# A channel-attention layer: feature average by row-tile pairs, and maxima and diagonal ahead of variance and reciprocal

## The diff under test

The average of the features was eight matmuls for an item, one for each row tile, with a constant weight of ones and 64 moving columns, summed in PSUM. It becomes four matmuls with a pair of row tiles as the weight (128 x 128) and one moving column of ones; the result, one column of 128 sums, is copied to SBUF by VectorE and then multiplied as a broadcast weight with two stacked identities (`twice`), which adds the two halves and spreads the average over all partitions. In the steps in which both `b` and `f` are channel items, VectorE's order changes: `diag_B` moves in front of the variance, `fill` behind `shift_B`, and `x_F` behind `low_B`. No other order changes.

```diff
--- before.py
+++ after.py
@@ -113,6 +113,9 @@
         smb = sb("smb", [P, D])
         shift = sb("shift", [P, D])
         diag = sb("diag", [D, D])
+        pairsum = sb("pairsum", [P, 1])
+        onef = sb("onef", [P, 1])
+        twice = sb("twice", [P, D])
         hsum = sb("hsum", [P, 2])
         hm = sb("hm", [P, 2, D])
         z08 = sb("z08", [P, T])
@@ -153,6 +156,7 @@
         MEANS = P
         MAXIMA = P + D
         DEG = 2 * VQ
+        PAIRSUM = P + 2 * D
 
         def mask_bank(t):
             return acc[:, t % CH].bitcast(BF16).rearrange("p (j i) -> p j i", i=P)
@@ -161,7 +165,7 @@
             mask_nat mask_tr maskT_dve maskT_act acc_free deg_ps deg_sb deg1_sb base_sb base2_sb
             ln_sum ln_cent ln_sq ln_ss ln_var ln_rstd h_done tr_done hT_done pj_done s1_done hp_done s1bc_done hc_done
             ab_done e1_done ln1_done feat_done sc_done smb_done shift_done
-            smx_done mxt_done mcol_done diag_done mbc_done hm_done z08_done pre_done ex_done
+            smx_done mxt_done mcol_done diag_done pairsum_done twice_done mbc_done hm_done z08_done pre_done ex_done
             vq_done below_done c_done miss_done scm_done ee_done chE_done topcopy_done top_done rest_done low_done main_done
             diff_done den_done rden_done att_done filled_done pos_done en_done em1_done
             conv_done conv_relu_done osum_done ocent_done osq_done oss_done ovar_done orstd_done
@@ -254,6 +258,7 @@
             g.memset(onesb[:], 1.0)
             g.memset(mhalf[:], -0.5)
             g.memset(mone[:], -1.0)
+            g.memset(onef[:], 1.0)
             g.memset(smx[:], 0.0)
             g.memset(wext[0][:], 0.0)
             g.memset(wext[1][:], 0.0)
@@ -360,6 +365,7 @@
                 v.tensor_reduce(mcol[0:r], pj[0:r, 1, 0:P], AX_X, ALU.max).then_inc(S["mcol_done"], 1)
                 if b[0] == CHAN:
                     dve.wait_ge(S["mcol_done"], n)
+                    v.tensor_copy(pairsum[:], pj[:, 1, PAIRSUM:PAIRSUM + 1]).then_inc(S["pairsum_done"], 1)
                     v.tensor_scalar(diag[:], ident[0:D, 0:D], mcol[:], None, ALU.mult).then_inc(S["diag_done"], 1)
 
             def shift_B(b, par):
@@ -584,19 +590,19 @@
                 elif b and from_chan:
                     sum_A(a)
                     cent_A(a)
+                    diag_B(b)
                     diff_F(f, other)
-                    fill(f, other)
                     var_A(a)
                     rden_F(f, other)
-                    diag_B(b)
                     shift_B(b, other)
+                    fill(f, other)
                     hm_B(b, f, other)
                     att_F(f, other)
-                    x_F(f)
                     h_A(a, half)
                     top_B(b, other)
                     rest_B(b, other)
                     low_B(b, other)
+                    x_F(f)
                     feat_A(a, half)
                 else:
                     max_B(b, other)
@@ -709,6 +715,8 @@
             dve.wait_ge(S["base_sb"], 1)
             v.tensor_tensor(base[:], base[:], along(par_row(B_SELF)), ALU.add).then_inc(S["base2_sb"], 1)
             dve.wait_ge(S["base2_sb"], 1)
+            for k in range(2):
+                v.tensor_copy(twice[k * D:k * D + D], ident[k * D:k * D + D, k * D:k * D + D]).then_inc(S["twice_done"], 1)
             run(dve, step)
 
 
@@ -954,8 +962,10 @@
                 pe.wait_ge(S["smx_done"], avg_item(*b))
                 last = nc.tensor.transpose(pj[:, 1, 0:P], smx[:], ident[:])
                 if b[0] == CHAN:
-                    for t in range(T):
-                        last = mm(pj[:, 1, MEANS:MEANS + D], ones[:], feat[:, par, t], start=(t == 0), stop=(t == T - 1))
+                    for k in range(T // 2):
+                        last = mm(pj[:, 1, PAIRSUM:PAIRSUM + 1],
+                                  feat[:, par, 2 * k:2 * k + 2].rearrange("p t d -> p (t d)"), onef[:],
+                                  start=(k == 0), stop=(k == T // 2 - 1))
                 last.then_inc(S["mxt_done"], 1)
 
             def mbc_B(b, par):
@@ -964,7 +974,11 @@
                 if b[0] == CHAN:
 
                     pe.wait_ge(S["diag_done"], b[1] + 1)
-                    last = mm(pj[:, 1, MAXIMA:MAXIMA + D], ones[0:D], diag[:], start=True, stop=True)
+                    mm(pj[:, 1, MAXIMA:MAXIMA + D], ones[0:D], diag[:], start=True, stop=True)
+                    pe.wait_ge(S["pairsum_done"], b[1] + 1)
+                    if b[1] == 0:
+                        pe.wait_ge(S["twice_done"], 2)
+                    last = mm(pj[:, 1, MEANS:MEANS + D], pairsum[:].to_broadcast([P, P]), twice[:], start=True, stop=True)
                 else:
 
                     pe.wait_ge(S["mcol_done"], avg_item(*b))
```

## The computation

```python
h = jnp.maximum(_layernorm(x, axis=-1), 0.0)
x = x + _L2_gnn_ref(h, L2_gnn_w0, L2_gnn_b0, L2_gnn_wa, L2_gnn_ba, adj)

def _L2_gnn_ref(x, w0, b0, wa, ba, adj):
    feat = jax.nn.softplus(x * (INV_SQRT2 * w0[0, 0]) + b0[0])
    scores = feat * wa + ba
    mask = adj > 0
    logits = scores[:, None, :, :] * mask[None, :, :, None].astype(scores.dtype)
    logits = jnp.where(mask[None, :, :, None], logits, jnp.float32(-1000000000.0))
    attn = jax.nn.softmax(logits, axis=2)
    out = jnp.einsum('bijd,bjd->bid', attn, feat)
    return out
```

## Baseline

| | before |
|---|---|
| time, median of 3 runs | 540.59 us (538.61 to 540.71) |
| profiled execution: time, span | 537.88 us, 535.8 us |
| VectorE (DVE) busy | 467.2 us, 87% |
| TensorE (PE) busy | 453.9 us, 85% |
| ScalarE (ACT) busy | 366.3 us, 68% |
| GpSimd (POOL) busy | 79.3 us, 15% |
| mean granted clock of TensorE | 0.958 |
| chain that ended last | DVE 45%, ACT 22%, PE 22% |

### Its profile

The page is one execution under the profiler, slowest core; times in us unless marked ns, Lnnn a source line. Parts: engine busy times, 40 slices in busy tenths (PEclk is TensorE's granted clock), DMA queues, the critical chain, the costliest instruction groups (busy, mean ns, idle before and its releaser), DMA issues.

```text
span 535.8 us, 21922 instructions
## 1 busy us (share of the span) xinstructions
PE 453.9 (85%) x9940; PEld 424.1 (79%) x9940; DVE 467.2 (87%) x876; ACT 366.3 (68%) x867; POOL 79.3 (15%) x56
## 2 busy tenths in 40 slices
PE   1669999999989986885787988989979799999995
PEld 0459888988889876774687988989869688988885
DVE  3798999999987789898779999999698989999982
ACT  1655999999994654456654565663667689888962
POOL 2101101111011234222221001111101202222000
PEclk9978999999999999899798998989998899999998
DMA  7500000000000000000000000000000000000000
GB/s 252 225 2 4 3 4 2 4 3 4 2 4 2 4 2 2 2 3 1 1 3 1 1 3 1 3 1 1 2 1 4 2 23 22 4 24 22 23 32 33
DMA packets 3708, 9.88 MB, mean 18 GB/s; under 512 B 1056, under 2 KB 1056, under 8 KB 3104
## 3 DMA queue, kind: packets, MB, share of 16 engines
q1 hardware_dynamic: 2560, 4.26, 2.2%
q10 hardware_dynamic: 1056, 4.23, 2.1%
HBM read 6.39 MB, written 2.10 MB: 16 GB/s over the span
## 4 chain that ended last, share of the span: by engine, by line
DVE 45%; ACT 22%; PE 22%; issue 4%; POOL 0%; ACTq 0%
ACT below L788 11%; PE acc L998 6%; PE acc L1001 6%; DVE rden L480 5%; DVE hits L397 4%; DVE hits L405 3%; PE pj L940 3%; PE acc L1006 3%; DVE cent L311 3%; DVE low L450 3%; DVE lnsum L303 3%; DVE rest L442 3%; DVE var L318 2%; DVE smb L339 2%; DVE att L492 2%
## 5 line engine op out<-in xcount | busy, mean ns | idle before, releaser
L998 PE MATMUL acc<-top,hits 128*128 128x65 bf16 x1024 | 193.0, 195 | 15.1 <-DVE hits L405 15.1
L998 PE MATMUL acc<-rest,hits 128*128 128x65 bf16 x1024 | 192.9, 196 | 0.0
L1001 PE MATMUL acc<-low,hits 128*128 128x65 bf16 x1024 | 192.8, 194 | 0.0
L1001 PE MATMUL acc<-rest,hits 128*128 128x65 bf16 x1024 | 192.7, 195 | 0.0
L1001 PE MATMUL acc<-top,hits 128*128 128x65 bf16 x1024 | 192.6, 194 | 0.0
L998 PE MATMUL acc<-low,hits 128*128 128x65 bf16 x1024 | 192.5, 194 | 0.0
L1006 PE MATMUL acc<-top,maskT 128*128 128x64 bf16 (+1 forms) x1024 | 143.5, 210 | 8.2 <-DVE low L450 8.2
L1006 PE MATMUL acc<-rest,maskT 128*128 128x64 bf16 (+1 forms) x1024 | 143.2, 210 | 0.0
L1006 PE MATMUL acc<-low,maskT 128*128 128x64 bf16 (+1 forms) x1024 | 143.2, 209 | 0.0
L788 ACT ACTIVATE below<-s1bc,hp 128x1024 int8<-128x1024 f32 x128 | 143.2, 1148 | 0.1
L998 PEld LDWEIGHTS acc<-top,hits 128*128 128x128 fp8e4 x1024 | 101.3, 99 | 27.2 <-DVE hits L405 17.0
(11 more groups left out here) (144 smaller groups left out, 961.3 us busy)
## 6 DMA issues: line engine op xcount, KB each, us to landing
hits<-in_adj ACTq DMA_DIRECT2D x4, 1024.0 KB, 8.7
out_x<-x SPq DMA_DIRECT2D x8, 256.0 KB, 2.1
x<-in_x SPq DMA_DIRECT2D x1, 1536.0 KB, 14.7
x<-in_x SPq DMA_DIRECT2D x2, 256.0 KB, 3.0
acol<-in_L_gnn_a ACTq DMA_DIRECT2D x4, 0.2 KB, 2.6
wnat<-in_L_gnn_W ACTq DMA_DIRECT2D x2, 16.0 KB, 2.8
wconv<-in_L_gnn_W_self SPq DMA_DIRECT2D x2, 16.0 KB
wconv<-in_L_gnn_W_neigh SPq DMA_DIRECT2D x2, 16.0 KB
```

The costliest lines, as they stand in the source:

```text
L998: mm(acc[:, c, o:o + V], C[:, par, j, rowt], cuts[s_][:, j, 0:V], start=(j == 0 and s_ == 0), stop=False)
L1001: last = mm(acc[:, c, o + V:o + VQ], miss[:, par, j, rowt], cuts[s_][:, j, V:VQ], start=False, stop=(j == T - 1 and s_ == 2))
```

## Expected

The prediction took VectorE to set the pace in the channel layer, with `top` also needing ScalarE. Five steps adding 3.1 us and a sixth about 0.9 us sooner gave +2.2 us: 542.8 us, range 538.5 to 545.5.

## Timing with the edit

Slower: a run takes 1.0% more time than it did.

| | before | after |
|---|---|---|
| time, median | 539.67 us (538.61 to 540.71) | 545.41 us (543.42 to 546.26) |
| ratio to before | | 1.0101, 95% interval 1.0061 to 1.0141 |
| profiled span | 535.8 us | 540.9 us |
| mean granted clock of TensorE | 0.958 | 0.945 |

The kernel is 5.7 us (1.0%) slower. The traces are of single executions, 537.88 us before and 543.42 us after, each about 2 us under its median, so what the slower executions lose stands in no trace. The engines' sums hardly moved: the page after has VectorE at 467.8 us and TensorE at 454.0 us of busy time.

The account below looks back on a forecast made before the run.

Parts of the forecast that it names:

- First step: Channel layer: VectorE reaches `top` some 0.9 us sooner after the variance, but this becomes a wait for ScalarE's unshortened row.
- the other outcome that the prediction named: Channel steps: ScalarE's row starts earlier too, `top` doesn't wait; about 2.5 us saved, 538.1 us; chance of faster 0.13.
- Second step: Five channel steps: `x_F`, now behind `low`, is added to the cycle, about 0.62 us a step, 3.1 us more.
- Third step: Sixth step with the new order: ScalarE doesn't make the next channel item, and `h_A` comes about 0.9 us sooner.
- The sum, +2.2 us: Whole kernel: 3.1 us more in five steps and about 0.9 us sooner in the sixth, giving 542.8 us.
- The step that failed: Channel steps: the square hides maxima, diagonal and copy; the average takes about half of 1.90 us on TensorE, worth little.

## Afterwards

### Why the prediction was right in its direction and short in its size

The main cause: in the channel layer the new order exchanges one wait of VectorE of 0.52 us for two longer ones, 0.96 us for ScalarE ahead of `top` and, in four of six steps, 0.92 us for TensorE ahead of the maxima. (`top`, `rest` and `low` are the three parts that VectorE makes for TensorE's products, in this order.) The second wait comes from TensorE's clock, which in those four steps fell to half after a wait of 2.25 to 2.60 us for `low`, so that 48 matmuls took 4.50 us. From the start of `top` to the start of the next such a step takes 16.68 us in place of 15.34 us, and the kernel 545.4 us in place of 539.7 us. The forecast was 542.8 us, +2.2 us. That 545.4 us still lies inside the stated range, 0.1 us below its upper end, is luck: no term of the sum was for the clock.

- First step: VectorE reaches `top` 0.9 us sooner, but ScalarE's row behind the variance ends no sooner, so that turns into a wait. Right, and measured: the wait is 0.95 to 0.96 us in five steps, so the other outcome that the prediction named, ScalarE's row starting earlier too and 538.1 us, did not come. In the kernel before, ScalarE's square ended 0.03 us ahead of VectorE's need; a gain on VectorE alone had nowhere to go. With the changed kernel's exponential alone taken ahead of two other activations on ScalarE, the kernel took 540.3 us, within the noise of before, and a step 14.96 us; that edit also cut TensorE's wait for `low` to about 1.5 us, behind which the clock stayed up.
- Second step: `x_F` (the residual sum), now behind `low`, is added to the cycle, 0.62 us a step. Right as long as the clock stays up: with TensorE kept busy by extra matmuls that nothing reads, a step took 16.01 us, and 15.41 us with `x_F` put back as well. With `x_F` put back and nothing else, the time was 546.0 us, no better, because steps at half clock are held by a loop that `x_F` isn't in (up to 16.68 us either way), and the clock fell in two more places. So it is a cost of this step order, but undoing it alone doesn't cure it.
- Third step: in the sixth step, the last with the new order, `h_A` comes 0.9 us sooner. Right with the clock held. With the extra matmuls the distance from the fifth `top` to that `h` is 14.95 us against 15.32 us before, which is `x_F` of the fifth step added, 0.6 us, and about 1.0 us taken off.
- The sum, +2.2 us: with TensorE's clock held by extra matmuls the six distances, from `top` to `top` and the last to `h`, add up to 2.38 us more than before (95.38 against 93.00 us). So the forecast terms were right in size, and one term was missing.
- The step that failed: ScalarE's square of the centred input was to hide the maxima, the diagonal and the new copy, with TensorE's shorter average "worth little". TensorE's part was put at nothing, because it waits anyway. It was idle, and that was the trouble. Moved to the front of the step, the maxima wait for the first two products plus the average, and those two products come right behind TensorE's wait for `low`. The granted clock fell to 0.51 there, the level of 1.2 GHz, and the maxima waited 0.92 us in place of none. The missing term is 2.68 us, the difference between the six distances after (98.06 us) and with the extra matmuls (95.38 us).
- In the kernel before, TensorE idled as well, for the diagonal in mid-step. Behind two of the three waits of 1.92 to 1.96 us the clock fell too, as the line of one and its stretches show (the first ahead of the fall, the next two across it, the last at the two products that begin the next step):

```profile
326.18 0.43 PE L967 MATMUL pj<-diag,ones 64*128 64x64 f32 x2 [1.92 <-DVE diag L363]
```

```profile
326.00:326.60 0.60, 0.42 (x3) 1.00 0.00 0
326.60:327.50 0.90, 0.90 (x17) 0.90 0.00 0
327.50:328.50 1.00, 1.00 (x12) 0.50 0.00 0
```

```profile
333.40:336.10 2.70, 2.70 (x51) 1.00 0.00 0
```

  But behind that wait came products that VectorE didn't need at once, and the two products that begin the next step were at 1.00 again: behind the first, the distances with and without such a fall are all 15.32 to 15.36 us. The change moved the idle time to the place ahead of work that everything then waits for.
- Another account, that the new form of the average is the cost, falls as main cause, though the form isn't free. With the new form alone a step took 0.4 us more than before, in the wait ahead of the shift, and the kernel 543.1 us. With the new order alone the kernel took 546.8 us, and the six distances 101.46 us against 98.06 us with both, as eight matmuls in front of the maxima take longer than four.
- What stays open: how much of 5.7 us each part costs by itself can't be summed, since a step is the longer of two loops and the parts act on both. Nor was it tried to keep the clock up in the sixth step as well: in five of the six other kernels tried it fell there behind a wait of 3.12 to 3.94 us for `h`, and from that `h` to the next it was 15.0 us in place of 13.4 us. ScalarE's exponential was not moved in the kernel before by itself, so whether the old order with it is the fastest of all is not shown. Which of these waits the clock falls behind, and which not, stays open as well.

### What to carry to other kernels

Before work of one engine is moved ahead, look at what else its next consumer needs: here ScalarE's row ended 0.03 us ahead of the old need, so 0.9 us saved on VectorE turned into 0.96 us of waiting. Look as well at what the engine that now delivers earlier did just before. An idle TensorE may be at half speed when it is called, as in four of five steps here, and a fall of the clock in mid-step, ahead of products not needed at once, cost nothing here that the steps show, while the same fall ahead of the product that the loop hangs on cost 0.67 us a step. When a part is undone and the time doesn't move, read the distance from one instruction to its next instance, step by step: two loops of 16.0 and 16.7 us look like one in the total.

### What the runs showed of the hardware

TensorE's granted clock in these steps was either 1.00 or about half. After waits of 2.25 to 2.60 us for `low` it fell to about half in four of the five steps of the kernel after; after one of 2.54 us it didn't, and after waits of 1.19 to 1.56 us (exponential taken first) and 0.59 us (extra matmuls) it stayed at 1.00. So the length of the wait alone doesn't tell it: in the kernel before it fell behind waits for the diagonal of 1.92 and 1.93 us and not behind one of 1.96 us, and with the pairs alone it fell behind one of 1.53 us (the wait, and a stretch 1.3 us later):

```profile
345.71 0.43 PE L977 MATMUL pj<-diag,ones 64*128 64x64 f32 x2 [1.53 <-DVE diag L369]
```

```profile
347.00:349.00 2.00, 2.00 (x26) 0.61 0.04 8
```

The 48 matmuls that begin a step took 4.50 us where the clock fell, and about 2.7 us where it didn't. The Trainium skill, page "TensorE: Matmul & The Clock Gate", section "HAM oscillation — how this bites in real kernels", tells of a kernel whose TensorE waits for a DMA in every tile and so begins each tile at half rate; this trace agrees in part, with VectorE in the place of the DMA: the granted clock was 0.51 behind a wait of 2.60 us, but it fell in four of five steps and not in every one. Extra matmuls that nothing reads saved 0.66 to 0.69 us in each of the four steps in which the clock had fallen, but in that kernel it then fell behind a wait of 3.26 us in the sixth step, and 1.6 us went again.
